# Biased logits written back into the score banks, and alignment distances refined and moved by row halves

## The edit

In layers 1 and 3 the biased logits are written over the scores in their PSUM bank and read there by ScalarE. With the SBUF buffers go VectorE's wait for the exponential of two units before and the marker that it waited for on its own chain (`link.empty()`). TensorE's next scores in a bank wait for the exponential instead of for the maximum.

The distances are refined by halves of the rows (32 of 64, all 16 columns) instead of halves of the columns. The first half's logarithm waits until both column halves of the raw distances are there. Each half has its own mark, and the transfers go in three sets of 16: the first half of the upper rows, the second half (`middle`), the lower rows. The walk waits for groups of lanes of each set. GpSimd's zero of the pad column has a mark of its own. A few pairs of semaphores elsewhere are merged into one, with the counts adapted.

```diff
@@ att_pe
-                        pe.wait_ge(sm_[a + ("_exp" if wide else "_nmax")], 2 * p - 2)
+                        pe.wait_ge(sm_[a + "_exp"], 2 * p - 2)
@@ att_act
-                            src = scores_at[u % 4][:, lo:hi] if wide else logit[:, u % 2, lo:hi]
+                            src = scores_at[u % 4][:, lo:hi]
@@ att_dve
-                    if u >= 2:
-                        dve.wait_ge(sm_[a + "_exp"], u - 1)
-                    link.empty()
                     for n in range(2):
                         ...
                         last = dve.tensor_tensor_reduce(
-                            out=logit[:, u % 2, lo:hi], in0=scores_at[u % 4][:, lo:hi],
+                            out=scores_at[u % 4][:, lo:hi], in0=scores_at[u % 4][:, lo:hi],
@@ dist_act
-            for k in range(NDC):
-                act.wait_ge(sm_["d_pos"], k + 1)
-                act.activation(dinv[:, k * DCW:(k + 1) * DCW], d2[:, k * DCW:(k + 1) * DCW], ACT.Ln,
-                               bias=tiny[:, :]).then_inc(sm_["d_ln"], 1)
-            for k in range(NDC):
-                y = dinv[:, k * DCW:(k + 1) * DCW]
-                act.wait_ge(sm_["d_ln"], k + 1)
+            for n in range(NDC):
+                act.wait_ge(sm_["d_pos"], NDC + n)
+                y = row_half(dinv, n)
+                act.activation(y, row_half(d2, n), ACT.Ln, bias=tiny[:, :]).then_inc(sm_["d_ln"], 1)
+                act.wait_ge(sm_["d_ln"], n + 1)
                 act.activation(y, y, ACT.Exp, scale=-0.5).then_inc(sm_["d_inv"], 1)
@@ dist_dve
-                dve.tensor_scalar(a, a, 0.0, None, ALU.max).then_inc(sm_["d_pos"], 1)
+                if k == 0:
+                    dve.tensor_scalar(a, a, 0.0, None, ALU.max).then_inc(sm_["d_pos"], 1)
+                    continue
+                for n in range(NDC):
+                    h = v3(a, DQ)[:, :, n * near:(n + 1) * near]
+                    dve.tensor_scalar(h, h, 0.0, None, ALU.max).then_inc(sm_["d_pos"], 1)
-            for k in range(NDC):
-                a, y, t = (v[:, k * DCW:(k + 1) * DCW] for v in (d2, dinv, dtmp))
-                dve.wait_ge(sm_["d_inv"], k + 1)
+            for n in range(NDC):
+                a, y, t = row_half(d2, n), row_half(dinv, n), row_half(dtmp, n)
+                dve.wait_ge(sm_["d_inv"], n + 1)
                 link(dve.tensor_tensor(t, a, y, ALU.mult))
                 link(dve.scalar_tensor_tensor(out=a, in0=t, scalar=-0.5, in1=y, op0=ALU.mult, op1=ALU.mult))
                 ...
@@ skew
-            eng.wait_ge(sm_["d_done"], NDC + 1)
+            eng.wait_ge(sm_["pad_zero"], 1)
+            eng.wait_ge(sm_["d_done"], 1)
+            near = DQ // NDC * BW
             for n, (lo, hi) in enumerate(SKEW):
                 for k in range(lo, hi):
-                    eng.dma_start(dskew[k:Q:LANES, LAG * k * BW:(LAG * k + DQ) * BW], dnat[k:Q:LANES, :]) \
+                    eng.dma_start(dskew[k:Q:LANES, LAG * k * BW:LAG * k * BW + near], dnat[k:Q:LANES, 0:near]) \
                         .then_inc(sm_[f"skew{n}"], 16)
+            eng.wait_ge(sm_["d_done"], 2)
+            for n, (lo, hi) in enumerate(MIDDLE):
+                for k in range(lo, hi):
+                    eng.dma_start(dskew[k:Q:LANES, LAG * k * BW + near:(LAG * k + DQ) * BW], dnat[k:Q:LANES, near:]) \
+                        .then_inc(sm_[f"middle{n}"], 16)
 ...
@@ forward_dve
-                for n, (lo, hi) in enumerate(SKEW):
-                    if s == LAG * lo:
-                        dve.wait_ge(sm_[f"skew{n}"], 16 * (hi - lo))
-                if s == DQ:
-                    dve.wait_ge(sm_["lower"], 16 * K)
+                for name, first, groups in (("skew", 0, SKEW), ("middle", DQ // NDC, MIDDLE), ("lower", DQ, LOWER)):
+                    for n, (lo, hi) in enumerate(groups):
+                        if s == first + LAG * lo:
+                            dve.wait_ge(sm_[f"{name}{n}"], 16 * (hi - lo))
```

More of the change, by code:

```diff
@@ L202, in build @@
             f1_sh_gu f1_sh_gelu f1_sh_hid f1_gath f1_xg f1_gu f1_gelu f1_hs f1_hT f1_hid
-            f1_wT f1_wTc f1_down f1_eout f1_y
-            f2_logit f2_exp f2_coef f2_cT f2_cTc f2_up f2_hidA f2_hidD f2_down f2_acc f2_y
+            f1_wT f1_down f1_eout f1_y
+            f2_logit f2_exp f2_coef f2_cT f2_up f2_hidA f2_hidD f2_down f2_acc f2_y
             half_ready bias3_ready x_out f2_diff sqc_ready aa_full xf_ready sqx_ready norms_ready bb_full
-            d_full d_pos d_ln d_inv d_done best_ready
-            tables_set pads_set dpad_set lower
+            d_full d_pos d_ln d_inv pad_zero d_done best_ready
+            tables_set pads_set dpad_set
             forward seg_in seg_last span_ready seg_full looked on_ready on_turned
             m_expanded meet_full jrow_ready
-            expanded tern_ready ternT_full ternT_ready f3_q f3_qT f3_qTc f3_y
+            expanded tern_ready  ternT_ready f3_q f3_qT
         """.split()
@@ L215, in build @@
         SKEW = [(0, 1), (1, 3), (3, 6), (6, 11), (11, K)]
-        names += [f"skew{n}" for n in range(len(SKEW))]
+        MIDDLE, LOWER = [(0, 4), (4, 9), (9, K)], [(0, K // 2), (K // 2, K)]
+        names += [f"{a}{n}" for a, g in (("skew", SKEW), ("middle", MIDDLE), ("lower", LOWER)) for n in range(len(g))]
         sm_ = {n: sem(n) for n in names}
@@ L933, in f1_pe @@
                 last.then_inc(sm_["f1_gu"], 1)
-            pe.wait_ge(sm_["f1_wTc"], 1)
+            pe.wait_ge(sm_["f1_wT"], 2)
             for z in range(2):
@@ L981, in f1_act @@
                 last = act.copy(woneT[:, i * 512:(i + 1) * 512], bT[i][:, :])
-            last.then_inc(sm_["f1_wTc"], 1)
+            last.then_inc(sm_["f1_wT"], 1)
             for j in range(2):
@@ L1062, in build, with row_half @@
         cost3 = cost.rearrange("p (s c) -> p s c", c=BW)
+        def row_half(ap, n):
+            return v3(ap, DQ)[:, :, n * (DQ // NDC):(n + 1) * (DQ // NDC)]
         seg4 = seg.rearrange("p (k t c) -> p k t c", t=SR + 1, c=BW)
@@ L1134, in dist_dve @@
                                    bT[0][:, 0:W].unsqueeze(2).to_broadcast([P, W, DQ]), ALU.add))
+            near = DQ // NDC
             for k in range(NDC):
@@ L1139, in dist_dve @@
                                               in1=wsum[:, k * DCW:(k + 1) * DCW], op0=ALU.mult, op1=ALU.add))
-                dve.tensor_scalar(a, a, 0.0, None, ALU.max).then_inc(sm_["d_pos"], 1)
-            for k in range(NDC):
-                a, y, t = (v[:, k * DCW:(k + 1) * DCW] for v in (d2, dinv, dtmp))
-                dve.wait_ge(sm_["d_inv"], k + 1)
+                if k == 0:
[7 more added lines that the diff above has]
+                dve.wait_ge(sm_["d_inv"], n + 1)
                 link(dve.tensor_tensor(t, a, y, ALU.mult))
                 link(dve.scalar_tensor_tensor(out=a, in0=t, scalar=-0.5, in1=y, op0=ALU.mult, op1=ALU.mult))
[L1147 to L1150, removed]
+                dst = dnat.rearrange("p (i c) -> p c i", c=BW)[:, 1:BW, n * near:(n + 1) * near]
+                dve.scalar_tensor_tensor(out=dst, in0=a, scalar=1.5, in1=t, op0=ALU.add,
                                          op1=ALU.mult).then_inc(sm_["d_done"], 1)
@@ L1171, in skew @@
             eng.wait_ge(sm_["dpad_set"], 1)
-            eng.wait_ge(sm_["d_done"], NDC + 1)
+            eng.wait_ge(sm_["pad_zero"], 1)
+            eng.wait_ge(sm_["d_done"], 1)
+            near = DQ // NDC * BW
             for n, (lo, hi) in enumerate(SKEW):
                 for k in range(lo, hi):
-                    eng.dma_start(dskew[k:Q:LANES, LAG * k * BW:(LAG * k + DQ) * BW], dnat[k:Q:LANES, :]) \
+                    eng.dma_start(dskew[k:Q:LANES, LAG * k * BW:LAG * k * BW + near], dnat[k:Q:LANES, 0:near]) \
                         .then_inc(sm_[f"skew{n}"], 16)
-            for k in range(K):
-                eng.dma_start(dskew[k:Q:LANES, (LAG * k + DQ) * BW:(LAG * k + HR) * BW], dnat[Q + k:2 * Q:LANES, :]) \
-                    .then_inc(sm_["lower"], 16)
+            eng.wait_ge(sm_["d_done"], 2)
[3 more added lines that the diff above has]
+                        .then_inc(sm_[f"middle{n}"], 16)
+            for n, (lo, hi) in enumerate(LOWER):
+                for k in range(lo, hi):
+                    eng.dma_start(dskew[k:Q:LANES, (LAG * k + DQ) * BW:(LAG * k + HR) * BW], dnat[Q + k:2 * Q:LANES, :]) \
+                        .then_inc(sm_[f"lower{n}"], 16)
         def forward_dve(dve):
@@ L1353, in tables_pe @@
         def tables_pe(pe):
-            pe.wait_ge(sm_["ternT_ready"], 1)
+            pe.wait_ge(sm_["ternT_ready"], 2)
             pe.wait_ge(sm_["jrow_ready"], 3)
@@ L1433, in half_pool @@
             f = pk_["flag"]
-            pool.memset(v3(dnat, BW)[:, :, 0:1], 0.0).then_inc(sm_["d_done"], 1)
+            pool.memset(v3(dnat, BW)[:, :, 0:1], 0.0).then_inc(sm_["pad_zero"], 1)
             pads_pool(pool)
-            pool.wait_ge(sm_["d_done"], NDC + 1)
+            pool.wait_ge(sm_["d_done"], 2)
```

(18 more changed lines are left out.)

## The program it belongs to

```python
# layer 1: 16 heads, 8 wide, rotary positions, a bias by distance, a mask
scores = einsum('bhqd,bhkd->bhqk', Q, K) * scale + slopes[h] * -abs(i - j)
attn = softmax(where(mask, scores, -inf))
# layer 2: alignment of the two sequences
D = sqrt(maximum(aa + bb - 2 * a @ b.T, 0))            # 256 x 256 distances
R[i, j] = D[i, j] + min(R[i-1, j], R[i, j-1], R[i-1, j-1])
# ... walked back from the last cell; rows of the context are added along the path
# layer 3: 16 heads, 8 wide, a mask
scores = where(mask == 0, -inf, einsum('bhsk,bhtk->bhst', q, k) / sqrt(8))
attn = softmax(scores)
```

## Baseline

| | |
|---|---|
| time, median of 3 runs (lowest to highest) | 342.78 us (341.72 to 342.86) |
| the profiled execution's own time | 341.87 us |
| its span on the slowest core (all cores) | 339.7 us (336.8 to 339.7) |
| busy on that core: PE, DVE, ACT, POOL | 228.1, 217.4, 98.2, 19.2 us |
| layer 1's attention, about 111 to 138 us: PE, DVE, ACT busy of 27.4 us | 23.08, 18.64, 21.27 us |
| layer 3's attention, 316.5 to 332 us: PE, DVE, ACT busy of 15.5 us | 11.68, 9.81, 10.64 us |
| the alignment's steps, 182 to 249 us: DVE busy of 67 us | 61.13 us |

### Profiler output for the unedited kernel

One profiled execution on the slowest core, in us unless ns is written; L12 is line 12 of the kernel. 1 busy time (PEld: TensorE's weight loads), 2 busy tenths in 40 slices (PEclk: granted clock), 3 DMA queues, 4 the chain that ended last, 5 costly groups with the idle time before them and its releaser, 6 DMA issues.

```text
span 339.7 us, 5517 instructions; the slowest of 8 cores (336.8 to 339.7 us)
## 1 busy us (share of the span) xinstructions
PE 228.1 (67%) x1805; PEld 180.3 (53%) x1805; DVE 217.4 (64%) x1125; ACT 98.2 (29%) x288; POOL 19.2 (6%) x51
## 2 busy tenths in 40 slices
PE   5999999999999798888950000000280569899771
PEld 4856669799899555775840000000270229799550
DVE  0366752555343676474476999999999888544554
ACT  0467850522221689324233000000000001231660
POOL 2000001000002400101102000000000000001200
PEclk9999999999999999999985555555575557999995
DMA  7999999500004920000000000000100000000000
GB/s 175 287 332 260 280 337 311 127 0 2 0 2 104 296 97 0 3 2 0 2 2 12 17 6 0 1 0 2 25 19 0 0 1 2 0 0 3 0 3 8
DMA packets 11998, 23.07 MB, mean 68 GB/s; under 512 B 3385, under 2 KB 5569, under 8 KB 11586
## 3 DMA queue, kind: packets, MB, share of 16 engines
q1 hardware_dynamic: 11970, 22.73, 22.8%
HBM read 22.03 MB, written 0.07 MB: 65 GB/s over the span
## 4 chain that ended last, share of the span: by engine, by line
PE 47%; DVE 34%; issue 9%; ACT 6%; DMA 2%; POOL 1%; SPq 0%; POOLq 0%; DVEq 0%; ACTq 0%
PE bank L293 7%; PE bank L690 7%; DVE arena L1205 7%; DVE best L1201 6%; DVE best L1195 5%; PE bank L676 4%; PE bank L371 4%; ACT probs L448 3%; DVE arena L1376 3%; PE bank L355 3%; PE bank L567 3%; PE bank L1468 2%; PE bank L393 2%; PE bank L1479 2%; DMA arena<-w_wk 2%
## 5 line engine op out<-in xcount | busy, mean ns | idle before, releaser
L293 PE MATMUL bank<-ident 128*128 128x128 f32 x332 | 48.9, 307 | 72.1 <-DVE arena L1205 69.9
L293 PEld LDWEIGHTS bank<-ident 128*128 128x128 f32 x332 | 46.0, 220 | 73.4 <-issue 70.3
L1195 DVE TENSOR_TENSOR best<-arena 64x16 f32<-64x16 f32 x158 | 26.6, 168 | 7.9 <-DMA arena<-arena 2.1
L690 PE MATMUL bank<-xnT,arena 128*128 128x256 f32 x128 | 29.2, 381 | 0.6 <-DVE work L757 0.6
L1205 DVE TENSOR_TENSOR_SCAN arena<-best,arena 64x17 f32<-64x17 f32 x158 | 29.2, 185 | 0.1
L371 PE MATMUL bank<-ident,probs 128*128 128x128 f32 x160 | 24.3, 283 | 7.0 <-ACT probs L448 5.3
L448 ACT ACTIVATE probs<-logit,nmx 128x256 f32<-128x256 f32 x48 | 24.0, 500 | 12.9 <-DVE nmx L489 12.9
L371 PEld LDWEIGHTS bank<-ident,probs 128*128 128x128 f32 x160 | 16.9, 140 | 16.7 <-ACT probs L448 12.8
L690 PEld LDWEIGHTS bank<-xnT,arena 128*128 128x128 f32 x128 | 23.7, 190 | 4.0 <-DVE work L757 1.0
L757 DVE TENSOR_TENSOR work<-probs,bank 128x512 f32<-128x512 f32 x16 | 11.0, 687 | 18.0 <-ACT probs L712 17.8
L1201 DVE STREAM_SHUFFLE best<-arena 64x1 f32<-64x1 f32 x156 | 22.3, 143 | 0.0
(11 more groups left out here) (290 smaller groups left out, 390.6 us busy)
## 6 DMA issues: line engine op xcount, KB each, us to landing
arena<-w_g SPq DMA_DIRECT2D x1, 2176.0 KB, 13.4
arena<-w_u SPq DMA_DIRECT2D x1, 2176.0 KB, 19.7
arena<-w_d SPq DMA_DIRECT2D x1, 2176.0 KB, 23.0
arena<-w_w SPq DMA_DIRECT2D x1, 2048.0 KB, 17.5
arena<-w_gate SPq DMA_DIRECT2D x1, 1792.0 KB, 12.9
arena<-w_up SPq DMA_DIRECT2D x1, 1792.0 KB, 17.7
arena<-w_wk SPq DMA_DIRECT2D x1, 512.0 KB, 5.8
arena<-w_wq SPq DMA_DIRECT2D x1, 512.0 KB, 8.4
```

Of the source, the lines that this page charges most:

```text
L293: pe.matmul(bk[:, 0:P], ident[:, :], ident[:, :], start=True, stop=True)
L690: last = pe.matmul(bk[n % 2][:, c * S:(c + 1) * S], wt[:, o:o + P], xnT[:, :], start=True, stop=True)
L1195: dve.tensor_tensor(best[:, s % 2, 1:BW], cost3[:, s, 1:BW], cost3[:, s, 0:W], ALU.min).then_inc(sm_["best_ready"], 1)
```

## Forecast, written ahead of the run

VectorE and the transfer behind it bound the distances ahead of a serial walk; TensorE's work per pair limited the attentions' gain. Gains of 2.1 + 1.8 = 3.9 us gave 338.9 us, range 337.0 to 341.1.

## On the chip

Run time went down by 1.4%.

The changed kernel takes 337.91 us (median of 4 runs, 337.74 to 338.33), the kernel before 342.78. The ratio is 0.9858 with a 95% interval from 0.983 to 0.9887: 4.9 us less. Timed once more, beside more runs of the kernel before, the ratio was 0.9878 (0.9844 to 0.9912), 4.2 us less. The profiled execution took 338.01 us and its span on the slowest core is 335.9 us (333.5 to 335.9 over the cores).

The account below looks back on a forecast made before the run.

Parts of the forecast that it names:

- The walk's start: End of the distances: first transfer issued when one row half is ready, walk starts near 179.9 instead of 181.96, 2.1 us gained.
- the later sets land in time: Distances to walk: 48 transfers, one per 0.52 us, take 25 us; each set lands before the walk reaches its rows.
- The walk's length: Serial walk at some 0.42 us a step: no loss booked, the 2.1 us gained all ahead of it.
- The attentions: Layers 1 and 3: an estimated 0.15 us less for each of 12 pairs of units, 1.8 us.
- TensorE's own work for a pair: Attentions: 2.80 us of work per pair, so at most 0.3 us a pair can go.
- the 3.12 us from pair to pair: Attentions before the change: spacing of pairs of units, read from one pair's starts, 121.41 to 124.53.
- The 7.4 us of idling ahead of the biasing: Layers 1 and 3: VectorE's idling in its own queue before the biasing, part of it each attention's start, which stays.
- The biasing was taken at 421 ns: Attentions: VectorE's biasing, 421 ns, was taken to cost the same into PSUM.
- the doubling named as the way to slower: Attentions: writing the bank being read doubles 0.42 us, 48 calls add 20 us, some 6 reach the end: 346.7 us; slower 0.04.

## Review

### Why the prediction was right, and where it was not

**The main cause.** The forecast was 338.9 us, 3.9 less; measured were 337.9 us, 4.9 less, and 4.2 less in a second timing. The gain that the change itself shows has two parts of about the same size, as forecast, 1.8 and 1.5 us. Row halves let the first transfer start one half earlier, and what VectorE had idled (2.12 us) is now filled with the second half's refinement: 15.69 us from the layer norm to the walk became 13.40, of which the walk gave back 0.79. Biased logits in the score banks took VectorE's waits out of the attentions: 28.89 became 27.93 us in layer 1, 16.19 became 15.68 in layer 3, and 0.15 us ahead of each, 1.77 us in all. With each part built alone, each showed its own stretches to within 0.05 us and the other's as before, and each took 2.3 us off the time. So the stretches that the change touches give 3.3 us, less than forecast. That the time fell by more than forecast owes to other stretches, of which the forecast had nothing; so it is partly luck that the two lie 1 us apart and no more.

**The walk's start, forecast 2.1 us earlier: right, measured 2.3.** The first half's transfer hides behind the refinement of the second half, as said, and the later sets land in time: no step of the walk that waits for one takes more than 0.50 us. There is little to spare: the first transfer is issued 2.07 us ahead of the walk, and needed 2.04 in the kernel before.

**The walk's length, taken as unchanged: the step that failed.** The prediction booked the earlier start as all gained ahead of a serial walk, and asked only whether the transfers would land in time. It did not ask what ran on the other engines in the gap that it closed. GpSimd's three two-operand operations had stood in VectorE's idle time; now they run beside the walk's steps 2 to 4, which take 0.68, 0.56 and 0.55 us for 0.42. With these operations moved into an earlier gap of VectorE the three steps took 0.42 again and the walk 67.38 us instead of 67.86. Of the other 0.31 us, 0.28 are four added waits for transfers, 0.07 us each, by the length of their steps. The prediction had both at nothing, so the row halves are worth 1.5 us net, not 2.1.

The Trainium skill ("SBUF — State Buffer", section "SBUF: two separate sides") says that VectorE and GpSimd share one pair of SBUF ports under an exclusive lock, for which a VectorE operation with two SBUF inputs stands against a GpSimd operation that reads SBUF, and that the loser waits for the whole instruction. The trace agrees: the zeroing, which reads nothing, slowed no step; a scan that began 0.01 us behind a GpSimd operation of 0.41 us took 0.44 instead of 0.18; and each of the three slowed VectorE operations ended 0.03 or 0.04 us behind the GpSimd operation that had started first.

**The attentions, forecast 1.8 us as 0.15 us for each pair of units: right in sum, 1.77 measured, but not in how it is spread.** TensorE's own work for a pair is the floor, as said: over two successive pairs in the middle of layer 1 it was busy 5.68 of 5.92 us before and is busy 5.69 of 5.70 after. But the 3.12 us from pair to pair, with 0.3 us free, held for every second pair only; those between came 2.80 us apart already. The former now come 2.88 us apart and the latter 2.82, and 0.34 us came from the first two pairs, 4.65 us for 4.99. So 0.15 us a pair, an estimate that was not worked out from rows, met the mean by luck. The 7.4 us of idling ahead of the biasing that the prediction read for both attentions are layer 1's alone; layer 3's 16 operations had 4.8 more. No term of the sum used them. The waits were most of the cause, and ScalarE's reading of a bank little or none: with both waits put back and the logits still in the banks, 0.78 of layer 1's 0.96 us and 0.46 of layer 3's 0.51 came back. With only the marker that VectorE sets and waits for on its own chain put back, 0.57 us of layer 1's came back. The biasing was taken at 421 ns; into a bank it costs 459. What that alone costs was not measured; with it the attentions still gained what was forecast, and the doubling named as the way to slower did not occur.

ScalarE's exponential fell from 500 to 479 ns by its row, and two in succession start 0.463 us apart instead of 0.506. The Trainium skill ("VectorE: DVE Perf Modes", section "The TRN2 errata") gives ScalarE 224 cycles at 1.2 GHz on top of the elements when reading SBUF and 172 when reading PSUM, which makes an estimate of 43 ns less. The trace agrees from start to start, 43 ns; the row's own length shows half of it.

**What was not forecast at all: about half a microsecond of clock.** Behind the walk, 16 matmuls that only keep TensorE busy stand ahead of the next real work, and they took from 5.13 to 6.34 us in three kernels: less where the granted clock rose from 0.50 (1.2 GHz) sooner. That stretch was 0.47 us shorter in the changed kernel than before (0.28 in its second profile), and 0.8 us shorter with either part alone.

**What stays open.** The stretches add up to 3.7 us in the first profile and, with the same 0.15 us ahead of layer 1's attention, 3.6 in the second; the timings gave 4.9 and 4.2. The cores reach layer 1's attention up to 2.6 us apart in the profile before and 4.2 in the second of the changed kernel, and the slowest one counts. Most of that spread is how long a core's first 16 matmuls take, 3.69 to 6.26 us before, which the change does not touch. Executions of the kernel before lie between 340.9 and 343.4 us. The rest is of that size, but it was not isolated.

### What to carry to other kernels

When an engine's idle time is closed, look first at what the other engines did in it: work that cost nothing there will now run beside the critical one. Here it gave back 0.48 of 2.29 us, a fifth, and the added waits another eighth. A wait on an engine's own semaphore behind the arrival of data can lengthen a pipeline even where the engine has idle time: here by 0.15 us in every second pair. A place for the result that makes both that wait and the wait for a reader unnecessary was worth 1.2 us, although VectorE's operation itself became 9% longer by it. And compare stretches core by core from a common event: 2.6 us between the cores hide parts of 1.5 us.

### What the runs showed of the hardware

- A VectorE operation of two inputs that starts behind a two-operand GpSimd operation of 0.41 to 0.47 us took 0.30 to 0.44 us instead of 0.17 or 0.18, and ended 0.03 or 0.04 us after it; a GpSimd memset of 0.96 us beside the same steps cost nothing.
- The biasing of 128 x 256 takes 459 ns with its output in the bank that it reads, 421 with its output in SBUF; the accumulator read behind it has 143 ns instead of 82 (its row overlaps the next operation).
- ScalarE's exponentials of 128 x 256 start 0.463 us apart when they read a bank and 0.506 when they read SBUF; their rows differ by half of that, 479 and 500 ns.
- One more semaphore wait cost VectorE 0.07 us in a chain of short dependent steps (0.49 for 0.42).
- 16 fp32 matmuls of 128 x 128 took from 5.13 to 6.34 us at the same place of three kernels, as the granted clock rose from 0.50 sooner or later; a core's first 16 took from 3.69 to 6.26 us in one execution.
